# New places for the steps of the last attention body and of its tail, and three changes of order

### What does this kernel compute?

```python
# x: 8 batches x 512 tokens x 256; 16 token heads of 16, 8 channel heads of 32, 8 experts, top 2, hidden 1024
x = x + _layernorm(_L0_attn_ref(_layernorm(x), ...))
x = x + _layernorm(_L0_ffn_ref(_layernorm(x), ...))

def _L0_attn_ref(x, ...):
    x = x + _token_diffusion(_layernorm(x, ln1_w, ln1_b), Wqk_t, Wv_t, Wo_t, tau_t) * gamma1
    x = x + _channel_diffusion(_layernorm(x, ln2_w, ln2_b), Wqk_c, Wv_c, Wo_c, tau_c) * gamma2
    return x
# both diffusions: qk = x @ Wqk; dot = qk . qk; q2 = sum(qk * qk)
#   attn = softmax((2 dot - q2_i - q2_j) / sqrt(d) * tau); out = (attn @ (x @ Wv)) @ Wo
# token: over the 512 tokens of a head; channel: over the 32 channels of a head

def _L0_ffn_ref(x, ...):
    probs = softmax(xf @ w_router); topk_w, topk_idx = top_k(probs, 2)
    out = sum over the two chosen experts of topk_w * (gelu(xf @ w1[e] + b1[e]) @ w2[e] + b2[e])
```

### What was edited?

The last body gets a table of its own, `LAST_AT`, in which the steps of batch 5 stand earlier: the router's slots and the row lists of the first units move from position 13 to 9. `TAIL_AT` is laid out anew: the token output of batch 7 moves from slots 17 to 25 into slots 2 to 9, the rest of it follows some 4 to 8 slots earlier than before, and `tables` moves from slot 58 to 52. VectorE's normalization of the channel weights, which was part of step `mix` at position 14, is a step `weights_c` at position 13. VectorE's step `sq` now only copies the q norms out of PSUM; their split into parts is `np`, and both come ahead of the second split of q, which moves to position 7. The sync engine stores the norms ahead of the second half of q. Waits are adapted to the new order.

```diff
--- before.py
+++ after.py
@@ -65,20 +65,22 @@
 
 
 EARLY_AT = {8: ['norm1'], 9: ['z1']}
-PRE_AT = {0: ['xt0'], 1: ['xt1'], 2: ['qk0'], 3: ['qk1'], 4: ['split0'], 6: ['split1', 'sq'], 14: ['v0'], 15: ['v1']}
+PRE_AT = {0: ['xt0'], 1: ['xt1'], 2: ['qk0'], 3: ['qk1'], 4: ['split0'], 6: ['sq', 'np'], 7: ['split1'], 14: ['v0'], 15: ['v1']}
 POST_AT = {2: ['residual', 'untok0'], 3: ['untok1'], 4: ['ontok'], 5: ['proj'], 6: ['z2'], 8: ['x2t'], 9: ['qkc'], 10: ['gram'],
-           11: ['dist'], 12: ['soft_c'], 14: ['mix'], 15: ['weff']}
+           11: ['dist'], 12: ['soft_c'], 13: ['weights_c'], 14: ['mix'], 15: ['weff']}
 LATE_AT = {0: ['chan'], 1: ['chan_add'], 4: ['chan_stats'], 5: ['chan_norm'], 7: ['z3t0'], 8: ['z3t1'], 9: ['logits'], 10: ['soft'],
-           11: ['top'], 13: ['prefix', 'begin']}
-STEPS = [name for at in (EARLY_AT, PRE_AT, POST_AT, LATE_AT) for names in at.values() for name in names] + ['tables']
-TAIL_AT = {0: [('chan', B - 2)], 2: [('chan_add', B - 2)], 4: [('chan_stats', B - 2)], 7: [('chan_norm', B - 2)],
-           9: [('z3t0', B - 2), ('residual', B - 1)], 10: [('z3t1', B - 2)], 11: [('logits', B - 2)], 12: [('soft', B - 2)],
-           13: [('top', B - 2)], 16: [('prefix', B - 2)],
-           17: [('untok0', B - 1)], 18: [('untok1', B - 1)], 20: [('ontok', B - 1)], 22: [('proj', B - 1)], 25: [('z2', B - 1)],
-           26: [('x2t', B - 1)], 28: [('qkc', B - 1)], 30: [('gram', B - 1)], 32: [('dist', B - 1)], 33: [('soft_c', B - 1)],
-           36: [('mix', B - 1)], 38: [('weff', B - 1)], 40: [('chan', B - 1)], 42: [('chan_add', B - 1)], 43: [('chan_stats', B - 1)],
-           45: [('chan_norm', B - 1)], 47: [('z3t0', B - 1)], 48: [('z3t1', B - 1)], 49: [('logits', B - 1)], 50: [('soft', B - 1)],
-           51: [('top', B - 1)], 55: [('prefix', B - 1)], 58: [('tables', B - 1)]}
+           11: ['top'], 13: ['prefix']}
+LAST_AT = {0: ['chan'], 1: ['chan_add'], 2: ['chan_stats'], 3: ['chan_norm'], 4: ['z3t0'], 5: ['z3t1'], 6: ['logits'], 7: ['soft', 'top'],
+           9: ['prefix', 'begin']}
+STEPS = [name for at in (EARLY_AT, PRE_AT, POST_AT, LAST_AT) for names in at.values() for name in names] + ['tables']
+TAIL_AT = {0: [('chan', B - 2)], 2: [('chan_add', B - 2), ('residual', B - 1)], 3: [('untok0', B - 1)], 4: [('untok1', B - 1)],
+           5: [('chan_stats', B - 2), ('ontok', B - 1)], 7: [('proj', B - 1)], 8: [('chan_norm', B - 2)], 9: [('z2', B - 1)],
+           10: [('z3t0', B - 2)], 11: [('z3t1', B - 2)], 12: [('logits', B - 2)], 13: [('soft', B - 2)], 14: [('top', B - 2)],
+           17: [('prefix', B - 2)], 18: [('x2t', B - 1)], 20: [('qkc', B - 1)], 22: [('gram', B - 1)], 24: [('dist', B - 1)],
+           25: [('soft_c', B - 1)], 27: [('weights_c', B - 1)], 29: [('mix', B - 1)], 31: [('weff', B - 1)], 33: [('chan', B - 1)],
+           36: [('chan_add', B - 1)], 37: [('chan_stats', B - 1)], 39: [('chan_norm', B - 1)], 42: [('z3t0', B - 1)],
+           43: [('z3t1', B - 1)], 44: [('logits', B - 1)], 45: [('soft', B - 1)], 46: [('top', B - 1)], 50: [('prefix', B - 1)],
+           52: [('tables', B - 1)]}
 
 
 def schedule(eng, own):
@@ -86,14 +88,14 @@
     do = dict.fromkeys(STEPS + ["att", "att_end", "unit0", "drain0", "unit1", "drain1"], lambda *_: None)
     do.update(own)
 
-    def body(b, par, att=True, early=False, pre=False, post=False, late=False, first=False):
+    def body(b, par, att=True, early=False, pre=False, post=False, late=None, first=False):
         for pos in range(2 * SETS):
             if att:
                 do["att"](b, par, pos, first)
-            for flag, at, of, of_par in ((post, POST_AT, b - 1, 1 - par), (late, LATE_AT, b - 2, par), (early, EARLY_AT, b + 2, par),
+            for flag, at, of, of_par in ((post, POST_AT, b - 1, 1 - par), (late, late, b - 2, par), (early, EARLY_AT, b + 2, par),
                                          (pre, PRE_AT, b + 1, 1 - par)):
-                for name in at.get(pos, []):
-                    if flag:
+                if flag:
+                    for name in at.get(pos, []):
                         do[name](of, of_par)
             if att:
                 do["att_end"](b, par, pos, first)
@@ -104,10 +106,10 @@
     body(1, 1, early=True, pre=True, post=True)
     with eng.Fori(0, B // 2 - 2) as lap:
         b = 2 * lap + 2
-        body(b, 0, early=True, pre=True, post=True, late=True)
-        body(b + 1, 1, early=True, pre=True, post=True, late=True)
-    body(B - 2, 0, pre=True, post=True, late=True)
-    body(B - 1, 1, post=True, late=True)
+        body(b, 0, early=True, pre=True, post=True, late=LATE_AT)
+        body(b + 1, 1, early=True, pre=True, post=True, late=LATE_AT)
+    body(B - 2, 0, pre=True, post=True, late=LATE_AT)
+    body(B - 1, 1, post=True, late=LAST_AT)
     for name in ("unit0", "drain0", "unit1", "drain1"):
         do[name](B - 1, 1)
 
@@ -366,7 +368,9 @@
                     sp.dma_start(qs[m][k].rearrange("d h n -> h d n"), QP[:, m, k, :]).then_inc(q_written, 16)
 
             def store_norms(b):
-                at_least(sp, np_ready, b + 1)
+                wait_alone(sp, np_ready, b + 1, alone)
+                for g in range(GROUPS):
+                    at_least(sp, op_loaded[g], LOADS * b)
                 sp.dma_start(ns.rearrange("x h n -> h x n"), NP[:, :, :]).then_inc(q_written, 16)
 
             def load(b, m):
@@ -394,8 +398,8 @@
 
             def sq(b, par):
                 store(b, 0)
+                store_norms(b)
                 store(b, 1)
-                store_norms(b)
                 load(b, 0)
             do["sq"] = sq
             return do
@@ -699,6 +703,9 @@
 
                 take(b, 4)
                 v.tensor_copy(NF[:, 0, :], PA[0:H, :]).then_inc(pre_free, 1)
+            do["sq"] = sq
+
+            def parts(b, par):
                 dve.wait_ge(pre_free, PRE_USES * b + 5)
                 pre.did(v.tensor_copy(NP[:, 0, :], NF[:, 0, :]))
                 pre.wait()
@@ -707,7 +714,7 @@
                 pre.did(v.tensor_copy(NP[:, 1, :], NF[:, 1, :]))
                 pre.wait()
                 v.tensor_tensor(NP[:, 2, :], NF[:, 1, :], NP[:, 1, :], ALU.subtract).then_inc(np_ready, 1)
-            do["sq"] = sq
+            do["np"] = parts
 
 
             def untok(half):
@@ -794,7 +801,7 @@
                     r = slice(CDH * q, CDH * q + CDH)
                     i = v.tensor_copy(AT[r, :, r], LX[r, :, :])
                 i.then_inc(at_ready, 1)
-            do["mix"] = mixc
+            do["weights_c"] = mixc
 
             def chan(b, par):
                 ends.at(b)
@@ -921,6 +928,8 @@
 
                 if j == 0:
                     others_emptied(pe, b)
+                    if isinstance(b, int) and b == B - 2:
+                        emptied(pe, b + 1, 6)
                 at_least(pe, late_free, LATE_USES * b + j)
                 return late_bank(b)
 
@@ -1016,8 +1025,6 @@
             def untok(half):
                 def step(b, par):
                     pe.wait_ge(po_read, GROUPS * (b + 1))
-                    if isinstance(b, int) and b == B - 1:
-                        pe.wait_ge(late_free, LATE_USES * b)
                     for c in (2 * half, 2 * half + 1):
                         ps = givep(b, c)
                         for g in range(GROUPS):
@@ -1057,6 +1064,8 @@
 
             def x2t(b, par):
                 pe.wait_ge(z2_ready, b + 1)
+                if isinstance(b, int) and b == B - 1:
+                    pe.wait_ge(late_free, LATE_USES * b)
                 for k in range(KC):
                     ps = givep(b, 8 + k)
                     for c in range(C):
```

### Where does the old version spend its time?

The page is one execution under the profiler, slowest core; times in us unless marked ns, Lnnn a source line. Parts: engine busy times, 40 slices in busy tenths (PEclk is TensorE's granted clock), DMA queues, the critical chain, the costliest instruction groups (busy, mean ns, idle before and its releaser), DMA issues. The chain is left out here.

```text
span 1206.0 us, 18206 instructions
## 1 busy us (share of the span) xinstructions
PE 1060.9 (88%) x6204; PEld 738.8 (61%) x6204; DVE 637.7 (53%) x1844; ACT 720.1 (60%) x1106; POOL 387.6 (32%) x353
## 2 busy tenths in 40 slices
PE   3899989997999989997698886899999999989876
PEld 1234545544455444544388675788888888979862
DVE  5225263453634545254585467555555555657827
ACT  1697766655666666575554534466655666667715
POOL 5011031302313032222345214533444344343315
PEclk9899989999899999998899888899999999989988
DMA  7682616345163441642432221443334433455646
GB/s 262 121 239 63 228 32 211 86 152 151 38 208 82 155 146 55 242 159 68 152 102 97 75 75 54 157 136 133 125 126 144 147 118 127 123 168 185 184 172 263
DMA packets 48973, 167.68 MB, mean 139 GB/s; under 512 B 10160, under 2 KB 16688, under 8 KB 42864
## 3 DMA queue, kind: packets, MB, share of 16 engines
q1 hardware_dynamic: 38122, 136.94, 34.5%
q0 software_dynamic: 10560, 29.14, 7.8%
q10 hardware_dynamic: 198, 0.41, 0.2%
HBM read 102.74 MB, written 63.70 MB: 138 GB/s over the span
## 5 line engine op out<-in xcount | busy, mean ns | idle before, releaser
L583 ACT ACTIVATE E<-PS,VV 128x1024 f32<-128x1024 f32 x256 | 271.5, 1118 | 63.2 <-PE PS L960 59.4
L1698 PE MATMUL PH<-XP,W1P 128*128 128x512 f32 (+1 forms) x1104 | 239.1, 375 | 24.4 <-DVE XP L1622 16.7
L1726 PE MATMUL PY<-W2P,HP 128*128 128x256 f32 x1872 | 244.5, 288 | 11.7 <-issue 8.8
L1726 PEld LDWEIGHTS PY<-W2P,HP 128*128 128x128 f32 x1872 | 231.5, 193 | 15.7 <-issue 13.0
L1698 PEld LDWEIGHTS PH<-XP,W1P 128*128 128x128 f32 x1104 | 190.6, 197 | 63.5 <-DVE XP L1622 19.0
L1639 DVE TENSOR_TENSOR HP<-PH,HP 128x512 fp32r<-128x512 f32 x156 | 107.3, 691 | 108.0 <-ACT HP L1553 95.0
L1548 ACT ACTIVATE PH<-PH,B 128x512 f32<-128x512 f32 (+1 forms) x184 | 107.5, 596 | 71.0 <-PE PH L1698 56.4
L943 PE MATMUL PO<-E,VA 128*32 128x512 f32 x1024 | 147.8, 628 | 0.0
L960 PE MATMUL PS<-OPB,OPA 102*128 102x512 bf16 x512 | 138.4, 387 | 8.9 <-ACT E L583 5.7
L1471 POOL DMA_INDIRECT choice_rows<-Y,DI x78 | 78.1, 1002 | 179.6 <-DVE Y L1596 162.6
L960 PEld LDWEIGHTS PS<-OPB,OPA 102*128 102x128 bf16 x512 | 37.6, 98 | 156.0 <-issue 66.1
(11 more groups left out here) (240 smaller groups left out, 1281.4 us busy)
## 6 DMA issues: line engine op xcount, KB each, us to landing
expert_rows<-ZERO SPq DMA_DIRECT2D x8, 4160.0 KB, 12.4
WG<-experts SPq DMA_DIRECT2D x23, 1152.0 KB
WG<-experts SPq DMA_DIRECT2D x23, 1028.0 KB
OPB<-q_parts SPq DMA_DIRECT2D x186, 64.0 KB
YC<-choice_rows SPq DMA_DIRECT2D x8, 1024.0 KB, 13.6
q_parts<-QP SPq DMA_DIRECT2D x48, 128.0 KB
OPA<-q_parts SPq DMA_DIRECT2D x32, 192.0 KB
X<-x SPq DMA_DIRECT2D x8, 512.0 KB, 10.6
```

Source lines behind the costliest of these rows:

```text
L583: a.activation(E[:, s % 2, h, :, :], PS[:, u % 2, :, :], ACT.Exp, scale=vec("tau_t")[:, 4 * (s // 2) + h:4 * (s // 2) + h + 1]).then_inc(e ...
L1698: last = m.matmul(PH[:, u % BANKS, at:at + w], W1P[:, a, k * HID + c * P:k * HID + c * P + P], XP[:, o, k, 0:w], start=(k == 0 and (a, o) ...
L1726: last = m.matmul(PY[:, i, :], HP[:, a, at:at + P], W2P[:, o, c * D:(c + 1) * D], start=(c == 0 and (a, o) == terms[0] and i % 2 == 0), st ...
```

### How long did it take before?

| quantity | value |
|---|---|
| time, median of 3 runs | 1197.44 us (1196.48 to 1205.67) |
| profiled execution | 1207.83 us, span 1206.0 us, mean granted clock 0.95 |
| busy: TensorE matmul / weight load | 1060.9 us (88%) / 738.8 us (61%) |
| busy: VectorE / ScalarE / GpSimd | 637.7 us (53%) / 720.1 us (60%) / 387.6 us (32%) |
| one body, mix step to mix step | 428.94 to 500.41 us |
| last body, first channel output to the unit's first transpose | 510.49 to 584.40 us |
| expert units 0 to 3 with the tail | 589.49 to 756.47 us |
| TensorE idle in that tail, ahead of L1063 / L1097 / L1121 / L1698 | 3.03 / 5.97 / 5.23 / 10.67 us |

### What happened to the run time?

Faster: a run takes 3.5% less time than it did.

The changed kernel takes 1158.67 us (median; 1153.33 to 1165.84), the kernel before in the same comparison 1200.27 us. The ratio is 0.9653, with a 95% interval of 0.9624 to 0.9681: 3.47% or 41.6 us faster.

What follows compares the result with a forecast made beforehand. The prediction took TensorE, busy 88% of the span, as the bound, with its idle time to be won. Its terms, 17 + 11 + 8 + 3 - 3 = 36 us, taken from 1197 us, gave 1161 us, range 1148 to 1178.

Steps and rivals of the forecast that it cites:

- The bodies: In the bodies, TensorE's waits for the norms' copy and the channel weights should nearly vanish: 17 us of 20 won.
- The last body: In the last body, row lists four positions earlier remove 16 us of waits; 5 us given back, net 11.
- the 5 us: In the last body, estimated loss from VectorE's residual steps and untokening standing close together, and lists ahead of the gram.
- The tail: In the tail, idle times of 3.0, 6.0 and 5.2 us mostly go, net 8 us; earlier tables add 3 us.
- the spread steps: In the tail, producers and consumers further apart remove most of three idle times; after some 4 us back, net 8 us.
- the tables: In the tail, starting them from slot 52 leaves 7 us of TensorE idle time in place of 10.7: 3 us won.
- The untokening: In the tail, untokening in consecutive slots was estimated to give back some 4 us of the gain.
- The start: At the kernel's start, q's large second store ends last in place of the small norms: 3 us lost, an estimate.

### Why was the prediction right, and where its terms were off?

**The main cause.** The change takes away TensorE's waits for VectorE, and with them the stretches at half clock that follow such waits. The work is the same, but in the bodies, the last body and the tail TensorE was idle for 32.7 us less and busy for 19.1 us less. The norms' order alone gave 12.2 us, the channel weights as an earlier step 11.0 us, the two new tables together 14.7 us: 37.9 us of the 41.6 us measured for all. Of the 19.1 us, the bodies' 11.9 can be placed behind single waits (below). The tail's 4.4 cannot: with the tail's old table its busy time was 162.2, 158.2 and 158.4 us in three executions, beside 157.7 us in the changed kernel.

**The bodies: right mechanism, undersized.** The prediction gave them 17 us out of 20 us of waits. The waits did nearly vanish: ahead of the router's transpose they fell from 13.1 to 4.1 us in five bodies, ahead of the mix from 9.7 us to none, 18.7 us together. But the bodies became 22 to 31 us shorter, 27 in the mean (442.6 us, against 473.8, 470.9 and 464.8 us in three executions with the old bodies). The rest is TensorE's clock, which the sum left out. The stretches behind the waits, in columns stretch, length, busy (matmuls), granted clock, DMA share, GB/s. The kernel before, 7 us from the router's transpose in each of five bodies, behind waits of 2.6 us:

```profile
175.32:182.32 7.00, 7.00 (x32) 0.56 0.45 122
250.20:257.20 7.00, 7.00 (x40) 0.79 0.46 128
325.41:332.41 7.00, 7.00 (x32) 0.56 0.45 128
400.29:407.29 7.00, 7.00 (x40) 0.78 0.43 125
472.07:479.07 7.00, 7.00 (x40) 0.79 0.43 121
```

and the 6 us from the mix in two of five bodies, behind waits of 1.96 and 1.89 us (1.00 in the other three):

```profile
205.34:211.34 6.00, 6.00 (x23) 0.72 0.27 93
355.42:361.42 6.00, 6.00 (x23) 0.72 0.26 92
```

The changed kernel from the router's transpose, behind waits of 0.8 us:

```profile
176.69:183.69 7.00, 7.00 (x46) 1.00 0.12 30
243.11:250.11 7.00, 7.00 (x46) 1.00 0.16 42
313.76:320.76 7.00, 7.00 (x46) 1.00 0.15 40
380.88:387.88 7.00, 7.00 (x46) 1.00 0.16 42
447.95:454.95 7.00, 7.00 (x46) 1.00 0.15 40
```

Behind the router's transpose TensorE is busy throughout in both, but gets 32 or 40 matmuls done in place of 46. A granted clock of 0.56 for 7 us is a loss of 7 x 0.44 = 3.1 us, an estimate; the five add up to 10.6 us, and the two mixes to 3.4 us. With the 18.7 us of waits that makes 32.7 us, beside 31.2 us between the two profiles. With the norms' order alone changed, the five stretches behind the router's transpose had a clock of 1.00; with the weights alone changed, the five behind the mix did. The Trainium skill, TensorE: Matmul & The Clock Gate, part 1, says that the array's clock is gated down to 1.2 GHz by default and released to 2.4 GHz by activity, and in its section on a second failure mode that short idle times between groups of matmuls can make it go back and forth. The traces agree: from 46 us to the end of the bodies, both kernels' granted clock is 0.50 or 1.00 in slices of one microsecond, but for those in which it changes, and each stretch at the low level came behind a wait of 1.9 to 2.7 us, though not each such wait had one behind it.

**The last body: right mechanism, the price of it too small.** The prediction took away both of the old waits, 6.6 us in front of the mix and 9.7 us for the gathered rows, because the row lists come four positions earlier, and gave 5 us back for steps that now stand close together: 11 us. The stage became 8.3 us shorter (79.0 to 70.7). Both waits did go. The term that was off is the 5 us: in their place 10.7 us of other waits came or grew, so that idle time fell by only 5.5 us, and 2.8 us more came from the clock (1.00 in place of 0.89 over the stage). Some 4.6 us are what the prediction had in mind, the untokened output (1.8 us, and 0.6 us more at another place) and the gram behind the row lists (2.2 us). The rest it did not have: 3.4 us for VectorE, which comes to the gathered rows only behind the first unit's weights, 2.5 us ahead of a group of scores, where the profile names no releaser, and small ones. With the last body's old table and the new tail the stage took 79.0 us, with both tables 70.5 us, so the table is the cause. The two old waits lie on one path: with the weights alone moved ahead of the row lists, the mix stopped waiting, the transpose waited 18.3 us for its rows, and the stage was no shorter. Only the earlier gather helps here.

**The tail: right in size, by terms that cancel.** The prediction gave 8 us for the spread steps and 3 us for the tables, 11 us. The stage became 12.2 us shorter than in the profile before, 10.5 us against the mean of three executions with the old tail (194.5, 191.6 and 192.2 us). The three waits of 3.0, 6.0 and 5.2 us fell to 1.9, 2.0 and 1.6 us. The 6.0 us in front of the mix fell because the channel weights became a step of their own, and not by the distance between producer and consumer: with the new table but the old mix it was 6.1 and 5.5 us. That did little for the stage, which took 183.2 us with the new tables and the old mix, beside 182.3. The untokening cost 2.3 us in one wait, where 4 were given back. The wait behind the tables was foreseen at 7 us and measured at 7.0 us, but 3.1 us for the hidden layer's second parts came behind it. Together that is 10.2 us beside 10.7 us, so moving the tables won next to nothing in this execution; the gain is in the other steps.

**The start: right.** Three us were foreseen for the second half of q being stored last; the loads of the stored parts began at 31.1 us in place of 27.7, and the first scores came 3.7 us later in the changed kernel and 2.6 us later with the norms' order alone. In the other three kernels of this study they stood at 36.5 to 36.7 us, as before.

**The sum.** The terms were 17 + 11 + 8 + 3 - 3 = 36 us. With what was measured, and the old bodies and the old tail at their means of three executions, they are 27.2 (bodies) + 8.3 (last body) + 10.5 (tail with tables) - 3.7 (start) = 42.3 us, beside 41.6 us. So the sum was 5.6 us short of the 41.6. The bodies were 10.2 us more than foreseen (8.5 of it clock, 1.7 because more of the waits went than 17 us); the last body, 2.7 us too large, and the tail and the start, 0.5 and 0.7 us off, hid a part of that. That 1161 us came within 2.3 us of the measured time has a share of luck: the sum was taken from 1197 us, the median of three runs, and the ten runs of the comparison have 1200.3 us.

### What carries over to other kernels?

Price a wait of TensorE by its length and by the clock of what follows it: compare the same matmuls behind a short and a long wait, and look at how many fit into an equally long stretch. When several waits stand one behind the other ahead of a gather or a load, ask which of them sets when that transfer starts; taking away one that does not only lengthens the last. And before a stage of one profiled execution is taken as the base of a sum, look for the same code in other executions, since the clock can make it several us longer or shorter.

### What did the runs show of the hardware that was not expected?

The clock falls behind waits as short as 1.9 us, and not every time. Over the six profiled executions of this study there were 20 waits of 2.6 us ahead of the router's transpose, and the 7 us behind them had a clock of 0.55 to 0.80 in 16 cases and 1.00 in 4. Behind 20 waits of 1.8 to 2.1 us ahead of the mix the 6 us had a clock of 0.72 in 4 cases (waits of 1.88 to 1.96 us) and 1.00 in 16. Behind 10 waits of 0.8 us ahead of the router's transpose it was 1.00 each time. The same body code took between 464.8 and 473.8 us in three executions, with the same waits for norms and weights (13.1 and 9.7 us in each) but different clocks behind them (0.96, 0.97 and 0.99 over the whole stretch, in the order 473.8, 470.9, 464.8 us).

Here is one pair from the kernel before with the channel weights' step alone moved, behind waits of 2.58 us in both lines:

```profile
175.78:182.78 7.00, 7.00 (x40) 0.78 0.42 122
...
316.71:323.71 7.00, 7.00 (x46) 1.00 0.45 126
```

The DMA share is the same in both lines, so the busier DMA engines of the kernel before do not explain the drop. Why the clock falls behind one wait and not behind the next of the same length was not tried. The Trainium skill, TensorE: Matmul & The Clock Gate, part 1, says of the start of a kernel that the number of matmuls at the low clock varies from run to run with the phase of the hardware's look at the engine. No run here shows that phase.
